# Layer norm, attention and mixture of experts in one kernel: two parts of the probability products in one gap, and three pieces of work moved to other slots and engines

## The edit

Part five of the probability products moves into the gap of part four, behind it, for either half, and in gap 0 the parts now come after the other product of that gap instead of ahead of it. GpSimd masks group 4 of the first half in gap 5 (before: 6) and multiplies the gathered sums with the spread reciprocals in gap 8, ahead of that gap's mask (before: 9, behind it). x has two buffers: a row is loaded one step earlier, its statistics and deviations are taken one step earlier, and its layer norm is applied in gap 7 of the step before its transposition (before: gap 4 of the same step). VectorE copies the first 64 partitions of V, ScalarE the other 64 (before: ScalarE both).

```diff
@@ top
-    PV_GAP = {3: (0, 0, 0), 4: (0, 0, 1), 5: (0, 0, 2), 6: (0, 0, 3), 7: (0, 0, 4),
-              9: (0, 1, 0), 10: (0, 1, 1), 11: (0, 1, 2), 0: (-1, 1, 3), 1: (-1, 1, 4)}
+    PV_GAP = {3: [(0, 0, 0)], 4: [(0, 0, 1)], 5: [(0, 0, 2)], 6: [(0, 0, 3), (0, 0, 4)],
+              9: [(0, 1, 0)], 10: [(0, 1, 1)], 11: [(0, 1, 2)], 0: [(-1, 1, 3), (-1, 1, 4)]}
...
-        x_in = sb("x_in", [128, TT, D], fp32)
+        x_in = [sb(f"x_in{i}", [128, TT, D], fp32) for i in range(2)]
...
@@ sync
-            sp.dma_start(x_in[:, :, :], x_v[0, :, :, :]).then_inc(x_loaded, 16)
+            sp.dma_start(x_in[0][:, :, :], x_v[0, :, :, :]).then_inc(x_loaded[0], 16)
             sp.dma_start(ident[:, :], ident_dram).then_inc(ident_loaded, 16)
+            sp.dma_start(x_in[1][:, :, :], x_v[1, :, :, :]).then_inc(x_loaded[1], 16)
...
-                if has(4):
+                if has(5):
                     sp.wait_ge(xnT_ps_done, at(1, b, 3, 0))
-                    sp.dma_start(x_in[:, :, :], x_v[row(b, 4), :, :, :]).then_inc(x_loaded, 16)
+                    sp.dma_start(x_in[1 - par][:, :, :], x_v[row(b, 5), :, :, :]).then_inc(x_loaded[1 - par], 16)
@@ gpsimd
-            def deviations(b):
-                pool.wait_ge(var_done, at(1, b, 3, 0))
+            def deviations(b, off):
+                pool.wait_ge(var_done, at(1, b, off, 0))
...
-                    if c == 0 and has(3):
-                        deviations(b)
+                    if c == 0 and b == -3:
+                        deviations(b, 3)
+                    elif c == (6 if b == -3 else 0) and has(4):
+                        deviations(b, 4)
...
                     if c == 5 and has(2):
                         if b != -2:
                             rotate(b, 1)
+                    if c == 5 and has(0):
+                        mask_group(b, 0, 4)
+                    if c == 5 and has(2):
                         last_part(b, 0)
                     if c == 6 and has(2) and b != -2:
                         rest(b, 1)
-                    if c == 6 and has(0):
-                        mask_group(b, 0, 4)
                     if c == 7 and has(2) and b != -2:
                         last_part(b, 1)
+                    if c == 8 and has(-1) and b != B:
+                        normalise(b)
                     if c in GROUP_GAP and has(0):
                         mask_group(b, *GROUP_GAP[c])
...
-                    if c == 9 and has(-1) and b != B:
-                        normalise(b)
@@ scalar, copy_v
-                for r in range(2):
-                    nc.scalar.activation(
-                        v_pad[1 - par][64 * r:64 * r + 64, :, :, 16 * r:16 * r + 8],
-                        misc_ps[64 * r:64 * r + 64, :].rearrange("k (j p d) -> k j p d", j=NBLK, d=DH),
-                        ACT.Copy).then_inc(v_done, 1)
+                nc.scalar.activation(v_pad[1 - par][64:128, :, :, 16:24],
+                                     misc_ps[64:128, :].rearrange("k (j p d) -> k j p d", j=NBLK, d=DH),
+                                     ACT.Copy).then_inc(v_done, 1)
@@ tensor
-                    last = nc.tensor.transpose(misc_ps[:, 128 * t:128 * t + 128], x_in[:, t, :], ident[:, :])
+                    last = nc.tensor.transpose(misc_ps[:, 128 * t:128 * t + 128], x_in[1 - b % 2][:, t, :], ident[:, :])
...
-                    if c in PV_GAP and has(PV_GAP[c][0]):
-                        off, half, i = PV_GAP[c]
-                        pv(b, off, par if off == 0 else 1 - par, half, i)
-                    misc(b, par, c, has)
+
+                    if c == 0:
+                        misc(b, par, c, has)
+                    for off, half, i in PV_GAP.get(c, []):
+                        if has(off):
+                            pv(b, off, par if off == 0 else 1 - par, half, i)
+                    if c != 0:
+                        misc(b, par, c, has)
@@ vector
             def ln_stats(b, off):
-                dve.wait_ge(x_loaded, at(16, b, off, 15))
+                buf = (b + off) % 2
+                dve.wait_ge(x_loaded[buf], 16 * ((b + off) // 2 + 1))
                 for t in range(TT):
-                    nc.vector.bn_stats(stats[:, t, :], x_in[:, t, :]).then_inc(stats_done, 1)
+                    nc.vector.bn_stats(stats[:, t, :], x_in[buf][:, t, :]).then_inc(stats_done, 1)
...
-            def ln_apply(b):
-                dve.wait_ge(rstd_done, at(1, b, 3, 0))
+            def ln_apply(b, off):
+                dve.wait_ge(rstd_done, at(1, b, off, 0))
...
+            def copy_v(b, par):
...
+                dve.wait_ge(v_ps_done, at(1, b, 1, 0))
+                nc.vector.tensor_copy(v_pad[1 - par][0:64, :, :, 0:8],
+                                      misc_ps[0:64, :].rearrange("k (j p d) -> k j p d", j=NBLK, d=DH))\
+                  .then_inc(v_done, 1)
...
                     if c == 4:
-                        if has(3):
-                            ln_apply(b)
+                        if b == -3:
+                            ln_apply(b, 3)
...
+                    if c == 5 and has(1):
+                        copy_v(b, par)
...
-                    if c == 7 and has(1):
-                        row_maxima(b, 1, 0)
-                        add_bias(b, par)
+                    if c == 5 and b == -3:
+                        ln_stats(b, 4)
+                        ln_variances(b, 4)
+                    if c == 7:
+                        if has(1):
+                            row_maxima(b, 1, 0)
+                        if has(4):
+                            ln_apply(b, 4)
+                        if has(1):
+                            add_bias(b, par)
...
-                        if has(4):
-                            ln_stats(b, 4)
-                            ln_variances(b, 4)
+                        if has(5):
+                            ln_stats(b, 5)
+                            ln_variances(b, 5)
```

More of the change, by code:

```diff
@@ L221, in layernorm_attention_moe_kernel @@
         half_ready = sem("half_ready")
-        x_loaded = sem("x_loaded")
+        x_loaded = [sem(f"x_loaded{i}") for i in range(2)]
         res_loaded = sem("res_loaded")
@@ L795, in turn_back @@
                 for t in range(TT):
-                    last = nc.tensor.transpose(attn_ps[:, 128 * t:128 * t + 128], x_in[:, t, :], ident[:, :])
+                    last = nc.tensor.transpose(attn_ps[:, 128 * t:128 * t + 128], x_in[0][:, t, :], ident[:, :])
                 last.then_inc(turned_back, 1)
@@ L1073, in normalise_last @@
                 dve.wait_ge(last_recip, half + 1)
-                nc.vector.tensor_tensor(x_in[:, :, 64 * half:64 * half + 64].rearrange("n t (h d) -> n t h d", d=DH),
+                nc.vector.tensor_tensor(x_in[0][:, :, 64 * half:64 * half + 64].rearrange("n t (h d) -> n t h d", d=DH),
                                         heads[:, :, :, 0, :], of_half.unsqueeze(3).to_broadcast([128, TT, 8, DH]),
@@ L1088, in ln_variances @@
                 nc.vector.tensor_scalar(var_eps[:, :], mean_var[:, :, 1], EPS, None, ALU.add).then_inc(var_done, 1)
-            def ln_apply(b):
-                dve.wait_ge(rstd_done, at(1, b, 3, 0))
+            def ln_apply(b, off):
+                dve.wait_ge(rstd_done, at(1, b, off, 0))
                 for t in range(TT):
-                    nc.vector.tensor_scalar(x_in[:, t, :], x_in[:, t, :], mean_var[:, t, 0:1], rstd[:, t:t + 1],
+                    tokens = x_in[(b + off) % 2][:, t, :]
+                    nc.vector.tensor_scalar(tokens, tokens, mean_var[:, t, 0:1], rstd[:, t:t + 1],
                                             ALU.subtract, ALU.mult).then_inc(xn_done, 1)
+            def copy_v(b, par):
+                if b == -1:
+                    dve.wait_ge(pad_ready, 8)
+                dve.wait_ge(v_ps_done, at(1, b, 1, 0))
+                nc.vector.tensor_copy(v_pad[1 - par][0:64, :, :, 0:8],
+                                      misc_ps[0:64, :].rearrange("k (j p d) -> k j p d", j=NBLK, d=DH))\
+                  .then_inc(v_done, 1)
             def add_bias(b, par):
```

## The computation

```
xn  = layernorm(x)                                  # x: 16 rows of 512 tokens x 128
q, k, v = split(xn @ w_qkv)                         # 16 heads of 8
attn = softmax(causal(rope(q) @ rope(k).T * 8**-0.5)) @ v
top1 = argmax(mean over tokens(xn) @ Wr + br)       # one of 8 experts for a row
ffn  = relu(xn @ W1[top1] + b1[top1]) @ W2[top1] + b2[top1]
out  = x + attn @ w_out + ffn
```

## The kernel as it stood

| | before |
|---|---|
| time, median of three runs | 654.82 us |
| profiled execution: time, span | 655.22 us, 653.5 us |
| TensorE busy | 576.1 us (88% of the span) |
| VectorE busy | 504.8 us (77%) |
| GpSimd busy | 423.7 us (65%) |
| ScalarE busy | 414.4 us (63%) |
| mean granted TensorE clock | 0.966 |

### Profiler output for the unedited kernel

How to read it: one execution, slowest core, us unless ns; L and a number is a source line. 1 busy time by engine, 2 the same in 40 slices (tenths; PEclk the granted TensorE clock), 3 DMA queues, 4 the chain that set the end, 5 groups by cost and what they waited for, 6 DMA issues and landing times. The chain is left out here.

```text
span 653.5 us, 23383 instructions
## 1 busy us (share of the span) xinstructions
PE 576.1 (88%) x9068; PEld 332.4 (51%) x9068; DVE 504.8 (77%) x1045; ACT 414.4 (63%) x546; POOL 423.7 (65%) x729
## 2 busy tenths in 40 slices
PE   0357799999999999999999999999999999998865
PEld 0234455555656555565556565565646565544423
DVE  3538788979797988979797979889797978777502
ACT  1203277776767686767767676867677676767580
POOL 4424176776768777767767687777767675854562
PEclk9758899999999999999999999999999999999998
DMA  3153325454544544454645445455545445442121
GB/s 95 45 152 90 109 67 142 121 147 123 156 136 124 147 129 145 119 149 123 176 125 143 144 126 142 121 141 137 149 122 169 133 122 143 112 128 81 49 72 33
DMA packets 90022, 79.83 MB, mean 122 GB/s; under 512 B 26158, under 2 KB 73774, under 8 KB 89902
## 3 DMA queue, kind: packets, MB, share of 16 engines
q1 hardware_dynamic: 82330, 70.09, 39.0%
q10 hardware_dynamic: 7584, 8.26, 3.7%
HBM read 52.40 MB, written 25.13 MB: 119 GB/s over the span
## 5 line engine op out<-in xcount | busy, mean ns | idle before, releaser
L993 DVE TENSOR_REDUCE block_max<-ring_ps 128x16 f32<-128x1024 f32 x288 | 341.8, 1217 | 39.3 <-PE ring_ps L753 38.5
L582 ACT ACTIVATE probs<-ring_ps 128x1024 f32<-128x1024 f32 x288 | 283.8, 1025 | 111.9 <-PE ring_ps L716 110.8
L481 POOL TENSOR_SCALAR_AFFINE_SELECT probs<-probs 64x256 f32<-64x256 f32 x512 | 202.5, 412 | 101.9 <-ACT probs L582 78.5
L778 PE MATMUL pv_ps<-probs,v_pad 128*32 128x512 f32 (+7 forms) x2048 | 158.0, 415 | 2.0 <-POOL probs L481 1.4
L716 PE MATMUL ring_ps<-q_stack,k_stack 51*64 51x512 bf16 (+7 forms) x2048 | 115.9, 290 | 10.7 <-DVE block_max L993 9.8
L753 PE MATMUL ring_ps<-k_stack,q_stack 48*64 48x512 bf16 (+7 forms) x2048 | 115.4, 286 | 0.0
L778 PEld LDWEIGHTS pv_ps<-probs,v_pad 128*32 128x32 f32 x2048 | 50.9, 109 | 73.6 <-issue 48.9
L602 ACT ACTIVATE hT<-misc_ps,b_sb 128x512 f32<-128x512 f32 x64 | 44.0, 688 | 62.3 <-PE misc_ps L816 62.3
L744 PE MATMUL ring_ps<-mask 64*64 64x128 bf16 (+1 forms) x1152 | 68.1, 223 | 15.0 <-ACT probs L582 10.8
L716 PEld LDWEIGHTS ring_ps<-q_stack,k_stack 51*64 51x64 bf16 x2048 | 48.3, 105 | 58.0 <-issue 49.2
L744 PEld LDWEIGHTS ring_ps<-mask 64*64 64x64 bf16 x1152 | 35.3, 105 | 59.3 <-issue 51.2
(11 more groups left out here) (79 smaller groups left out, 671.6 us busy)
## 6 DMA issues: line engine op xcount, KB each, us to landing
w_sb<-in_L_ffn_W_dram SPq DMA_DIRECT2D x32, 256.0 KB, 2.8
pv_dram<-pv_sb ACTq DMA_DIRECT2D x30, 256.0 KB
q_parts_dram<-parts SPq DMA_DIRECT2D x32, 192.0 KB, 2.8
q_stack<-q_parts_dram SPq DMA_DIRECT2D x64, 96.0 KB
k_parts_dram<-parts SPq DMA_DIRECT2D x32, 192.0 KB, 2.8
k_stack<-k_parts_dram SPq DMA_DIRECT2D x64, 96.0 KB
x_in<-in_L_attn_x_dram SPq DMA_DIRECT2D x16, 256.0 KB, 3.1
q_stack<-q_parts_dram SPq DMA_DIRECT2D x64, 64.0 KB
```

What stands on the lines that cost most here:

```text
L481: pool.affine_select(out=view, in_=view, compare_op=ALU.is_ge, fill=0.0, base=0, pattern=[[0, view.shape[1]], [1, KB]], channel_multiplier ...
L582: nc.scalar.activation(probs[:, k % 9, :], scores_buf(k)[:, :], ACT.Exp, scale=SCALE)\
L778: last = nc.tensor.matmul(pv_ps[32 * p:32 * p + 32, KB * j:S], v_pad[par][:, j, PH * half + p, :], probs[:, ch, col:col + S - KB * j], sta ...
L993: nc.vector.tensor_reduce(block_max[:, k // 9, k % 9, :], max_buf(k)[:, :].rearrange("q (a c) -> q a c", c=KB), AX.X, ALU.max).then_inc(bl ...
```

## Timing with the edit

Slower: a run takes 2.3% more time than it did.

The change made the kernel slower: 670.61 us (median of four runs, 669.52 to 671.06) against 655.07 us (the three runs before and one more), a ratio of 1.0227 with a 95% interval of 1.0208 to 1.0247. That is 15.5 us more.

What follows compares the result with a forecast made beforehand. TensorE was taken to bound the middle rows, with 24.6 us of waits to win. Gains of 4.5 (normalisation), 3 (V copy), 0.5 (layer norm) and 0.5 us (start) made 8.5 us, so 646.5 us, range 638 to 655.

Steps and rivals of the forecast that it cites:

- The products of parts four and five follow each other in one gap, and should cost the same.: Probability products paired in one gap: no change in cost expected, and no term in the sum.
- Some 3 us earlier there is nothing left to wait for: GpSimd's normalisation one gap earlier: the output projection no longer waits for the sums; 4.5 us gained.
- TensorE's 6.6 us for the sums: TensorE's waits before the output projection for GpSimd's normalised sums, 55 to 600 us; counted whole, less give-back: 4.5 us.
- the forecast's list up to 600 us: TensorE's waits between 55 and 600 us: 6.6 us normalised sums, 9.4 us exponentials, 8.6 us block maxima; together 24.6 us.
- VectorE takes the layer norm up in gap 7, where it waits for the second expert product anyway: Layer norm moved from gap 4 to VectorE's wait in gap 7: 0.5 us gained.
- Half, about 0.6 us, leaves ScalarE's path: One of ScalarE's two V copies goes to VectorE, about 0.6 us in each of 15 rows; 3 us gained.
- The start: Second row's layer norm done a row earlier, ending TensorE's 5.69 us wait; next wait hardly moves, so 0.5 us gained.
- The other side: GpSimd's early mask and in-order wait delay masks and products about half a microsecond in 15 rows: 662 us; slower 0.12.

## Looking back

### Why the prediction was wrong

The forecast was a gain of 8.5 us; the change lost 15.5 us. The larger cause is two moves that meet: GpSimd masks group 4 ahead of the query's last part, which puts the reciprocals later into the SyncE queue, and it multiplies with these reciprocals a gap earlier, in order, with its masks behind. It stood 26.2 us for them in the kernel after, 16.7 us of it between 100 and 600 us and 9.5 us after that. With both moves put back the kernel took 660.93 instead of 670.61 us, 9.7 us less; with the early mask and its paired part alone put back 661.65 us, with the normalisation alone 663.45 us. So their shares can't be told apart: taking out either saves most of it. The smaller cause is the layer norm's place: with it back in gap 4 as well the kernel took 655.42 us, 5.5 us less and equal to the kernel before.

**"The products of parts four and five follow each other in one gap, and should cost the same."** This step failed, and the forecast had no term for it. No run shows the products themselves dearer; what the pairing asks for is. GpSimd must mask group 4 earlier, and does it ahead of the query's last part, 0.95 us of masks in the row shown. The query's write goes into the SyncE queue 2.06 us later against the expert product, and in that queue stand the reciprocals, the next x and the keys. On the kernel before that alone did no harm (653.53 us, ratio 0.9982, 0.9957 to 1.0006): it left TensorE waiting up to 1.7 us for keys in some rows and made the others 0.5 us shorter. There the write was 1.6 us later; in the whole change it is 2.06 us, and this delay meets the two other moves.

**"Some 3 us earlier there is nothing left to wait for": 4.5 us from normalising a gap earlier.** TensorE's 6.6 us for the sums did go. But GpSimd takes its work in order, and the reciprocals come by the delayed queue: it stood 16.7 us for them between 100 and 600 us, with masks and the last part of the maxima behind it. Without the early mask this wait was 2.9 us, and with and without the early normalisation the kernel then took 661.65 and 660.93 us, a difference smaller than the spread of either's runs. On the kernel before, where it hardly waited in these rows (0.5 us), the step still lost 2.6 us instead of winning 4.5. TensorE's waits for block maxima grew from 5.4 to 10.0 us, so that a wait gone from the list gave none of its time back; and in the last step, which the forecast's list up to 600 us leaves out, TensorE stood 6.0 us for masks behind the reciprocals, where it had stood 2.9 us for the sums. From the last bias on that kernel took 49.2 us, before 46.6 us.

**"VectorE takes the layer norm up in gap 7, where it waits for the second expert product anyway": 0.5 us gained.** The idle time there is 2.3 us in the row before, and the four operations took 1.73 us in most middle rows of gap 4. In gap 7 they run beside two subtractions on GpSimd and took 3.11 us, so the bias behind them came late. With this move as the only suspect left in the change, rows were 0.69 us longer (36.81 against 36.12 us) and the kernel 5.5 us slower. That the slowing comes from GpSimd's subtractions rests on the traces: in all eleven middle rows two of the four operations took 1.30 to 1.34 us and ended 0.08 to 0.09 us behind a subtraction, and with the layer norm in gap 4 of the same kernel none took longer than 0.35 us, and all four together took 1.1 us. A run without the subtractions there was not made.

**"Half, about 0.6 us, leaves ScalarE's path": 3 us from dividing the copy of V.** In the kernel that held this and the other small parts of the change the waits for exponentials were 8.4 us, before 9.0 us, and the time was the same (ratio 1.0002). The copies did not set these waits.

**The start, 0.5 us.** The first bias starts 2.6 us earlier than before (65.66 against 68.24 us), with the second row's layer norm no longer awaited. How much of this is the change is open: in the four kernels whose start is the old one the first bias starts between 66.15 and 68.34 us, in the seven with the new one between 65.01 and 66.67 us.

**The other side.** The sentence on how it might end slower named the right path, GpSimd masking ahead of the query's last part and then waiting in order for the reciprocals. Its 662 us was near what the early mask and the early normalisation gave on the kernel before without the layer norm (660.56 us), but the chance of slower, 0.12, was far too small. It left out the layer norm, and that the parts cost more together than singly: singly on their bases they cost 5.5 (layer norm), 2.6 (normalisation), -1.5 (early mask) and 0.3 us (the rest), 6.9 of 15.5 us. (The forecast's own sum is 0.2 us off: 654.82 less 8.5 is 646.3 us.)

What stays open: with the layer norm in gap 4 and the normalisation in gap 9 the early mask cost 5.3 us beside the rest of the change (660.74 against 655.42), though not on the kernel before. In the traces TensorE's waits for late keys are of one size in both (8.1 and 6.6 us); the interval of that run, 0.5 to 1.65% above before, is wide, and no run separates it further. Two differences are on record. The rest of the change puts the query's write another 0.5 us later. And in that kernel's profiled execution TensorE's granted clock was 0.50 from 150.5 to 153.9 us, just behind a stand of 1.69 us for the keys, and again from 594.3 to 597.7 us, while it stayed at 1.00 between 100 and 600 us in the kernel with the early mask alone and in the one without it; whether that is so in the other executions was not seen.

### What to carry to other kernels

An engine with idle time in a slot is not yet a place for work: look at what runs on its neighbours in that slot, since the same four operations took 1.1 us in one gap and 3.1 us in another. When a piece is moved ahead of another on an engine, follow what the overtaken piece feeds, above all an in-order DMA queue with unrelated transfers behind it. A blocking wait that is moved earlier on an engine holds up everything behind it; moves that cost little one by one (-1.5 and 2.6 us) can cost more together (4.5 us, and some 9 us beside the rest of the change), so time them together and take one out at a time. And read the waits of the last pass as well, where no other row's work covers them: a list that stops at 600 us missed 5 to 7 us of TensorE's waiting there.

### What the runs showed of the hardware

TensorE's granted clock fell twice in the middle of the kernel after, which it never did in the kernel before between 100 and 600 us. In the row above (windows: length, TensorE's busy time, granted clock, DMA share, GB/s):

```profile
318.00:323.00 5.00, 4.99 (x74) 1.00 0.53 136
323.00:324.00 1.00, 0.06 (x2) 1.00 0.44 147
324.00:326.00 2.00, 1.88 (x35) 1.00 0.49 156
326.00:327.00 1.00, 0.03 (x3) 0.81 0.86 187
327.00:330.00 3.00, 2.96 (x11) 0.50 0.78 223
330.00:335.00 5.00, 5.00 (x102) 1.00 0.28 86
```

TensorE was busy 0.06 us of one and 0.03 us of another microsecond, and then ran at half the clock, 1.2 instead of 2.4 GHz, for some 3.4 us: the eight products of a part took 1.94 us there instead of 1.07. So the two waits in that row cost more than their own 2.06 us; the row lasted 38.8 us, where most rows of this kernel last 36.7 to 37.2. The second fall, to 0.50 from 439.3 to 442.7 us, came with waits of 1.06 and 0.88 us, in a row of 38.7 us. A row with reciprocals almost as late (GpSimd stood 1.7 us) and the clock at 1.00 throughout lasted 37.2 us, so by an estimate from these three rows each fall cost about 1.5 us, some 3 us of this execution.

Four operations of 0.34 us on VectorE took 3.1 us beside two of 1.3 us on GpSimd: the first and the last ran at their usual length, and the two between ended only 0.08 to 0.09 us behind GpSimd's. The same shows in gap 4 of the kernel before, where they ran beside a subtraction and masks on GpSimd: 31 of 44 took 0.43 to 0.67 us, each ending 0.08 to 0.09 us behind one of GpSimd's.
